# Expert down products in three passes with two partial sums, the row weight applied to the hidden rows, and TensorE's rounds written out

## What was changed

`down` makes three matmuls for a lane instead of five. The two that multiply the same stationary tile by the high and by the low weights become one with 384 columns, which leaves two partial sums of 192 columns side by side in PSUM; each lane has a bank of its own (7, 0, 1). Banks 0 and 1 are also those of `rows`, so lanes 1 and 2 wait for the low parts of the next rows, and `rows` waits for the results of two rounds earlier. ScalarE copies the second partial sum to SBUF (`second_part`), VectorE adds the first (`results`). The weight of the row is multiplied in with the product of gate and up (`weighed_hidden`). VectorE's `low_rows` stands between lanes 1 and 2 of that product instead of behind all three. TensorE's loop over pairs of rounds is written out; expert numbers are loaded for two rounds at a time, behind lane 1 of `up`, where before they were loaded for three at the start of each pair.

```diff
...
-        def down_bank(j, last=False):
-            return bank[6 if last else 4][:, 0:D] if j == 2 else bank[7][:, j * D:(j + 1) * D]
+        def down_bank(j):
+            return bank[(7, 0, 1)[j]][:, 0:2 * D].rearrange("p (w d) -> p w d", w=2)
...
-                wait_apart(pool, s_dest, 2 * i + 2)
+                wait_apart(pool, s_dest, i + 1)
                 for j in range(LANES):
...
-            def results(i, odd, last=False):
-                act.wait_ge(s_dest, 2 * i + 2)
+            def second_part(i, odd):
+                act.wait_ge(s_dest, i + 1)
                 for j in range(LANES):
-                    act.wait_ge(s_dn, LANES * i + (2, 2, 3)[j])
-                    act.activation(ys[:, odd, j, :], down_bank(j, last), ACT.Copy,
-                                   scale=slot_gate[:, odd, j:j + 1]).then_inc(s_ys, 1)
+                    act.wait_ge(s_dn, LANES * i + j + 1)
+                    act.activation(ys[:, odd, j, :], down_bank(j)[:, 1, :], ACT.Copy).then_inc(s_y2, 1)
...
                 if before:
-                    results(i - 1, 1 - odd)
+                    second_part(i - 1, 1 - odd)
                 act.wait_ge(s_hT, i + 1)
...
             shared(3, 0, 1)
-            results(ROUNDS - 1, 0, True)
+            second_part(ROUNDS - 1, 0)
             shared(3, 1, HTILES)
...
                 if not isinstance(i, int) or i >= 2:
-                    dve.wait_ge(s_dest, 2 * i - 2)
+                    dve.wait_ge(s_dest, i - 1)
+                    dve.wait_ge(s_hs, LANES * (i - 1))
                 dve.tensor_copy(kept[:, odd, :, :], xs[:, odd, :, D:ROW]).then_inc(s_kept, 1)
...
+            def weighed_hidden(i, odd, j):
+                dve.wait_ge(s_si, LANES * i + j + 1)
+                dve.scalar_tensor_tensor(out=hs[:, j, :], in0=bank[2 + j][:, HID:2 * HID],
+                                         scalar=kept[:, odd, j, 1:2], in1=sgs[:, j, :], op0=ALU.mult,
+                                         op1=ALU.mult).then_inc(s_hs, 1)
+            def results(i, odd):
+                for j in range(LANES):
+                    dve.wait_ge(s_y2, LANES * i + j + 1)
+                    dve.tensor_tensor(ys[:, odd, j, :], down_bank(j)[:, 0, :], ys[:, odd, j, :],
+                                      ALU.add).then_inc(s_ys, 1)
...
-                for j in range(LANES):
-                    dve.wait_ge(s_si, LANES * i + j + 1)
-                    dve.tensor_tensor(hs[:, j, :], bank[2 + j][:, HID:2 * HID], sgs[:, j, :],
-                                      ALU.mult).then_inc(s_hs, 1)
+                dve.wait_ge(s_kept, i + 1)
+                weighed_hidden(i, odd, 0)
+                weighed_hidden(i, odd, 1)
                 if more:
                     low_rows(i + 1, 1 - odd)
-                dve.wait_ge(s_kept, i + 1)
+                weighed_hidden(i, odd, 2)
                 dve.scalar_tensor_tensor(out=pad[:, odd, :], in0=kept[:, odd, :, 0], scalar=0.0,
...
                     dve.wait_ge(s_st[odd], 16 * LANES * before)
-                dve.tensor_copy(slot_gate[:, odd, :], kept[:, odd, :, 1]).then_inc(s_dest, 1)
                 dve.wait_ge(s_pad, i + 1)
...
                     add_shared(2, (3,), 7)
+                else:
+                    results(i - 1, 1 - odd)
...
                 shared_hidden(3, m)
+                if m == 0:
+                    results(ROUNDS - 1, 0)
                 if m >= HTILES - 2:
...
+            experts = {}
+            def look_up(i, rounds):
+                for k, es in enumerate(experts_of(i, rounds)):
+                    experts[i + k] = es
...
             pe.wait_ge(s_eid, 1)
-            first, = experts_of(0, 1)
+            look_up(0, 1)
             pe.wait_ge(s_dlo, DOWN_CHUNKS)
...
                     pe.wait_ge(s_xl[odd * LANES + j], 16 * pair + 16)
+                if i >= 3:
+                    pe.wait_ge(s_ys, LANES * (i - 2))
                 for j in range(LANES):
...
                     pe.wait_ge(s_xlo, 2 * i + 2)
-                if j == 2 and not (isinstance(i, int) and i == 0):
-                    pe.wait_ge(s_hTc, 2 * i)
                 for n, (x, w) in enumerate(pieces(xst[odd], wgu, bass.ds(e * CHUNK, CHUNK), slice(j * P, (j + 1) * P))):
...
                         pe.wait_ge(s_hTl, 2 * i + 2)
-                    if j == 2 and more:
-                        pe.wait_ge(s_hs, LANES * (i + 1) + 3)
-                    for n, (x, w) in enumerate(pieces(hsT, wdn, bass.ds(es[j] * D, D), slice(j * P, (j + 1) * P))):
-                        mm = pe.matmul(down_bank(j, not more), x, w, start=n == 0, stop=n == 4)
-                    mm.then_inc(s_dn, 1)
-            def round_(i, es, before, more, odd, pair):
-                up(i, 0, es[0], 1 - odd)
-                up(i, 1, es[1], 1 - odd)
+                    elif more:
+                        pe.wait_ge(s_xlo, 2 * i + 4 + j)
+                    tok, cols, both = slice(j * P, (j + 1) * P), bass.ds(es[j] * D, D), down_bank(j)
+                    pe.matmul(both, hsT[:, 0, tok], wdn[:, 0:2, cols], start=True, stop=False)
+                    pe.matmul(both[:, 0, :], hsT[:, 1, tok], wdn[:, 0, cols], start=False, stop=False)
+                    pe.matmul(both, hsT[:, 2, tok], wdn[:, 2:4, cols], start=False, stop=True).then_inc(s_dn, 1)
+            def round_(i, more, odd, pair):
+                up(i, 0, experts[i][0], 1 - odd)
+                up(i, 1, experts[i][1], 1 - odd)
+                if more and i + 1 not in experts:
+                    look_up(i + 1, min(2, ROUNDS - 1 - i))
                 if more:
                     rows(i + 1, odd, pair)
-                up(i, 2, es[2], 1 - odd)
-                if not before:
+                up(i, 2, experts[i][2], 1 - odd)
+                if i == 0:
                     pe.wait_ge(s_shr, 2 * GT + 3)
                     shared_down(2, (3,))
-                if before:
-                    down(i - 1, True, before)
+                else:
+                    down(i - 1, more, experts[i - 1])
                 turn(i)
...
             shared_down(2, (1,))
-            round_(0, first, None, True, 1, 0)
+            round_(0, True, 1, 0)
...
-            def pair_of_rounds(n):
-                e0, e1, e2 = experts_of(2 * n, 3)
-                round_(2 * n + 1, e1, e0, True, 0, n + 1)
-                round_(2 * n + 2, e2, e1, True, 1, n + 1)
-            with pe.Fori(0, (ROUNDS - 3) // 4) as n:
-                pair_of_rounds(2 * n)
-                pair_of_rounds(2 * n + 1)
-            if (ROUNDS - 3) // 2 % 2:
-                pair_of_rounds((ROUNDS - 3) // 2 - 1)
-            e0, e1, e2 = experts_of(ROUNDS - 3, 3)
-            round_(ROUNDS - 2, e1, e0, True, 0, (ROUNDS - 1) // 2)
-            round_(ROUNDS - 1, e2, e1, False, 1, 0)
+            for i in range(1, ROUNDS):
+                round_(i, i < ROUNDS - 1, (i + 1) % 2, (i + 1) // 2)
             shared_up(3, 0)
-            down(ROUNDS - 1, False, e2)
-            pe.wait_ge(s_ys, SLOTS - LANES)
+            down(ROUNDS - 1, False, experts[ROUNDS - 1])
...
```

More of the change, by code:

```diff
@@ L170, in tower @@
         pad = sb("pad", [P, 2, LANES])
-        slot_gate = sb("slot_gate", [P, 2, LANES])
         dest = sb("dest", [P, 2, LANES], I32)
@@ L274, in tower @@
         s_dn = sem("s_dn")
+        s_y2 = sem("s_y2")
         s_ys = sem("s_ys")
```

## What the kernel has to compute

```python
def _L0_ffn_ref(x, router_w, w_gate, w_up, w_down, ws_gate, ws_up, ws_down, sg_w, sg_b):
    probs = jax.nn.softmax(x @ router_w, axis=-1)
    gates, idx = jax.lax.top_k(probs, TOPK_ROUTED)          # 2 of 8 experts
    gates = gates / jnp.sum(gates, axis=-1, keepdims=True)
    n_exp = router_w.shape[1]
    dense_g = jnp.sum(jax.nn.one_hot(idx, n_exp, dtype=x.dtype) * gates[..., None], axis=-2)
    g = jax.nn.silu(jnp.einsum('bsd,edh->bseh', x, w_gate))
    u = jnp.einsum('bsd,edh->bseh', x, w_up)
    expert_out = jnp.einsum('bseh,ehd->bsed', g * u, w_down)
    routed = jnp.einsum('bse,bsed->bsd', dense_g, expert_out)
    shared = jax.nn.silu(x @ ws_gate) * (x @ ws_up) @ ws_down
    alpha = jax.nn.sigmoid(x @ sg_w + sg_b)
    return alpha * shared + (1.0 - alpha) * routed

# B, S, D = 8, 256, 192; 8 experts of hidden size 192, shared hidden size 768
h = _L0_tok_ref(x, mask, W3, W5, W7, ln_gamma, ln_beta)    # three convolutions over one-hot ids, layer norm
h = h + _L0_attn_ref(_layernorm(h), Wq, Wk, Wv, Wo, Wg)    # causal linear attention, 4 heads of 64, gated
h = h + _L0_ffn_ref(_layernorm(h), router_w, w_gate, w_up, w_down, ws_gate, ws_up, ws_down, sg_w, sg_b)
return h
```

## The kernel as it stood

| | |
|---|---|
| time, median of 3 runs | 308.95 us (303.19, 308.95, 309.48) |
| profiled execution, its own time | 308.71 us, span 306.9 us |
| TensorE matmul busy | 278.1 us (91%) |
| VectorE, ScalarE, GpSimd busy | 181.6 (59%), 142.1 (46%), 121.8 us (40%) |
| window of the rounds, 208 to 277 us: TensorE, VectorE, ScalarE busy | 66.92, 40.98, 42.95 us of 69.00, granted clock 1.00 |
| matmuls of `down`, L1339 | 195, 24.3 us busy |
| idle of TensorE before matmuls of `up`, L1321, for issue | 3.5 us |

### One profiled run, no edit

How to read it: one execution, slowest core, us unless ns; L and a number is a source line. 1 busy time by engine, 2 the same in 40 slices (tenths; PEclk the granted TensorE clock), 3 DMA queues, 4 the chain that set the end, 5 groups by cost and what they waited for, 6 DMA issues and landing times.

```text
span 306.9 us, 5606 instructions
## 1 busy us (share of the span) xinstructions
PE 278.1 (91%) x1702; PEld 248.8 (81%) x1703; DVE 181.6 (59%) x535; ACT 142.1 (46%) x321; POOL 121.8 (40%) x136
## 2 busy tenths in 40 slices
PE   1589789999989998999999999789998999999992
PEld 1568688898977896767998988779998999998891
DVE  2755745696888687858446233255575656652275
ACT  3229714956944864346313012135665566654300
POOL 0420552347537373100477777002534543555200
PEclk9999956999999999999999999999999999999997
DMA  6999005003103206000024122322333333211595
GB/s 174 274 243 252 15 11 170 2 0 100 55 1 81 74 2 229 3 2 0 26 82 126 67 78 80 104 65 54 93 100 95 103 91 95 84 55 55 154 327 171
DMA packets 25163, 29.12 MB, mean 95 GB/s; under 512 B 3175, under 2 KB 21178, under 8 KB 25142
## 3 DMA queue, kind: packets, MB, share of 16 engines
q1 hardware_dynamic: 21624, 21.76, 26.2%
q0 software_dynamic: 3408, 7.02, 6.7%
q10 hardware_dynamic: 110, 0.08, 0.1%
HBM read 16.38 MB, written 12.46 MB: 94 GB/s over the span
## 4 chain that ended last, share of the span: by engine, by line
PE 52%; DVE 13%; issue 12%; POOL 10%; DMA 7%; ACT 2%; SPq 2%; POOLq 1%; DVEq 0%; ACTq 0%
PE bank L1321 12%; POOL sorted_x L460 7%; PE bank L1339 7%; PE bank L1127 6%; PE bank L1134 5%; DMA wgu<-routed 3%; PE bank L1102 3%; PE bank L1144 3%; PE bank L1086 3%; PE bank L1189 2%; POOL rstd L398 2%; SPq L380 2%; PE bank L1100 1%; PE bank L1309 1%; DVE xn L695 1%
## 5 line engine op out<-in xcount | busy, mean ns | idle before, releaser
L469 POOL DMA_INDIRECT routed<-ys,dest x39 | 37.9, 973 | 56.5 <-ACT ys L629 27.3
L1189 PE MATMUL bank<-x3t,wgu 128*128 128x512 f32 x240 | 58.9, 399 | 0.0
L1189 PEld LDWEIGHTS bank<-x3t,wgu 128*128 128x128 f32 x240 | 44.5, 188 | 10.5
L460 POOL DMA_INDIRECT sorted_x<-x,pos x32 | 32.6, 1018 | 29.6 <-DVE pos L930 20.2
L583 ACT ACTIVATE sg<-bank 128x512 f32<-128x512 f32 x24 | 14.4, 598 | 50.1 <-PE bank L1189 50.1
L398 POOL TENSOR_TENSOR rstd<-var_eps,half_neg 128x4 f32<-128x4 f32 x12 | 13.2, 1103 | 58.5 <-DVE var_eps L672 58.3
L768 DVE TENSOR_TENSOR hid<-bank,sg 128x512 f32<-128x512 f32 x24 | 16.6, 690 | 32.0 <-ACT sg L583 24.0
L1206 PE MATMUL bank<-wsdn,hid 128*128 128x192 f32 x192 | 32.3, 326 | 0.0
L1206 PEld LDWEIGHTS bank<-wsdn,hid 128*128 128x128 f32 x192 | 31.5, 190 | 0.5
L999 DVE TENSOR_TENSOR hs<-bank,sgs 128x192 f32<-128x192 f32 x39 | 14.0, 358 | 21.8 <-ACT sgs L622 21.3
L411 POOL TENSOR_TENSOR wgu<-stage,wgu 128x768 fp32r<-128x768 f32 x12 | 21.8, 1842 | 11.4 <-DVE xt L702 11.1
(11 more groups left out here) (154 smaller groups left out, 516.4 us busy)
## 6 DMA issues: line engine op xcount, KB each, us to landing
stage<-w_gu_dram SPq DMA_DIRECT2D x12, 384.0 KB, 3.4
sorted_x<-zero SPq DMA_DIRECT2D x1, 3783.0 KB, 21.6
xs<-sorted_x SPq DMA_DIRECT2D x39, 97.0 KB, 2.0
wgu<-routed SPq DMA_DIRECT2D x8, 384.0 KB, 7.4
stage<-w_dn_dram SPq DMA_DIRECT2D x4, 384.0 KB, 4.7
out_dram<-h SPq DMA_DIRECT2D x16, 96.0 KB, 2.1
ids<-windows_dram SPq DMA_DIRECT2D x4, 198.0 KB
routed<-ys,dest POOLq DMA_INDIRECT x39, 2.3
```

The costliest lines, as they stand in the source:

```text
L460: pool.indirect_dma_start(out=sorted_x, out_offset=bass.IndirectOffsetOnAxis(ap=pos[:, k, t:t + 1].bitcast(U32), axis=0), in_=x3[:, t, :], ...
L469: pool.indirect_dma_start(out=routed, out_offset=bass.IndirectOffsetOnAxis(ap=dest[:, odd, j:j + 1].bitcast(U32), axis=0), in_=ys[:, odd, ...
L1189: mm = pe.matmul(bank[2 + 2 * (m % 2) + k][:, :], w, x, start=n == 0, stop=n == 4)
```

## Expected

TensorE was taken to bound the rounds, with issue left between matmuls. Terms: -0.6 (`down`), -3 (expert numbers), +0.6 us (lost lead), sum -3 us or somewhat more; predicted 305.5 us, range 301 to 309.5.

## On the chip

The edit cost 2.8% of the run time.

The kernel after takes 314.6 us (median of 4 runs, 313.08 to 320.44) beside 307.02 us for the kernel before: ratio 1.0275, 95% interval 1.0217 to 1.0333. The profiled execution took 315.22 us, span 313.5 us. It is slower by over 2% and lies outside the predicted range. Some executions of a kernel run in a slower state, whatever the kernel: medians here count every execution, ratios and intervals only the fast ones.

A forecast was written before the change was run, and what follows sets the result against it.

The forecast's parts named there:

- the new adds on VectorE: VectorE in the rounds: three adds a round of about 0.36 us fit, as it is busy 41 of 69 us.
- Three passes: `down`: 0.32 us less a round, eaten by waits for low rows except in the last two, 0.6 us saved.
- stalls, saving and lost lead: `down` in the rounds: 0.6 us saved in the last two, 0.6 us lost as stalls take TensorE's lead.
- Expert numbers: TensorE's register loads: gaps of 3.5 us and slow matmuls of 1.5 us, 5 us; about 3 us go.
- About 3 us of the 5 go: TensorE's rounds: saving expected from moving the loads and dropping the loop, with 0.3 us estimated for a gap inside a round.
- Each of six loads leaves a gap: TensorE ahead of `up`: 0.40 us as a rule, 0.86 at a loop's turn, 1.40 at the first; 3.5 us in sum.
- The strongest way to slower: Rounds: `up` matmuls behind stalls take 2.00 us, low-row waits 0.4 us longer; eleven rounds lose 7 us, 313 us.

## Looking back

### Why the prediction was wrong

The forecast was 305.5 us (301 to 309.5), within 2% the likeliest; the kernel took 314.6 us beside 307.02, ratio 1.0275.

**The step that failed: the new adds on VectorE "fit: it is busy 41 of 69 us".** Busy share said that there was room; it said nothing of what the adds stand behind. The change puts the adds of the down results into VectorE's queue behind the row numbers of the next round, and these wait until the scatters of two rounds before have landed. The scatters in turn wait for adds. Before, ScalarE made the results and waited only for the row numbers of their own round, one round earlier, so scatters had two rounds to land; now row numbers, adds (0.36 us for the first), three scatters (started 1.28 us apart) and a landing (3.04 us after the last one's start) must go round once in each round. That takes 6.75 us. TensorE's round, 5.99 us in mean before, was 6.82 in mean once its lead was used up (230.30 to 271.24; the five rounds ahead took 6.05 to 6.10). This is the main cause of the outcome: with the adds moved ahead of that wait and nothing else touched the kernel took 308.67 us, 0.9936 of the kernel before where the change took 1.0275 of it, and the rounds fell from 82.63 to 77.52 us. The converse holds too: in the kernel before, making ScalarE's scaling wait for the next round's row numbers, one number in one wait, took 322.09 us beside 309.46.

**Why the ring was not seen.** The old and the new order of VectorE have the same wait for the same scatters, and only what stands behind it is new. With one exception of 2.1 us it cost nothing before, so a list of costly waits does not point at it. What prices it stood in the page of the profile before, 2.3 us from the issue of a scatter to its landing; the prediction has no term for it.

**Three passes: the saving is eaten, as predicted, and more.** The arithmetic was right: with no wait in it, `down` took 1.38 us for a forecast 1.39. The waits were foreseen too (lane 1 to start 0.72 us behind lane 0; in the kernel with the scatter wait at the end of the round it was 0.80). What was mis-sized is the start after a wait. It takes 0.13 us from VectorE's end to the first matmul. From the end of the matmul ahead, or of the wait, to its own end that matmul takes 0.44 us instead of 0.18. Of these 0.26 us, 0.16 is length that the matmul ahead covers in a stream, where the record is 0.34 us long; the other 0.10 is a longer record, 0.44. Its weight load starts with it (both at 246.17 in one kernel), where in the stream it starts 0.18 us ahead; whether that is the 0.10 was not tested. `down` ended 2.1 us behind its start instead of 1.77, and a round was 6.05 us instead of 5.65. With the ring gone, the rounds took 3.9 us more (77.52) than in the kernel before with its rounds written out (73.58), where the prediction had 0 for stalls, saving and lost lead together; work moved between VectorE and ScalarE is in this difference too. The Trainium skill's page "TensorE: Matmul & The Clock Gate", section "Step-by-step: what each phase is for", says that in a stream the drain of a matmul is hidden under the next one's fill, and that an isolated one pays for it. These traces agree for the 0.16 us, 0.34 of record against 0.18 in the stream.

**Expert numbers: direction right, size low.** "About 3 us of the 5 go"; with the rounds written out alone 4.5 us went (78.07 to 73.58) and the kernel took 304.94 us, 0.9883 of before. The 0.3 us estimated for a load inside a round is 0: no gap shows behind any set of ten matmuls, and the first gap shrank from 1.40 to 0.12 us. "Each of six loads leaves a gap" was misread, without harm to the sum: five leave one, 3.5 us together, and the last leaves none (the chain goes on at 266.61) though its ten matmuls take 1.97 us.

**The sum.** From the first round to the last: -4.5 us for the rounds written out, +3.9 for the three passes with their banks and waits, +5.1 for the ring, 4.6 together (78.07 to 82.63); behind the rounds the ring adds 2.4 us more (28.48 to 30.91), as the last down products wait 2.1 us for VectorE's queue. The kernel before had 29.69 us there, and 28.58 with its rounds written out. That makes 113.54 - 107.76 = 5.8 us from the first round on. The two profiled executions differ by 0.8 us more ahead of the rounds, in code that did not change, which makes the 6.6 us between their spans; the medians are 7.6 us apart, and the last 1 us is between executions and has no cause shown.

**The strongest way to slower gave 313 us, and half of its mechanism occurred.** It had the ten matmuls behind each stall at 2.00 us. In the kernel with the scatter wait at the end of the round, where each round stalls, they took 1.74 to 1.78 us; that the six transposes between let TensorE's queue gain its lead again is a reading, not shown. It also had `down` 0.4 us longer than reckoned in eleven rounds, and that nearly held: 2.1 us instead of 1.77. But that half, without the ring and set against what the written-out rounds gave back, left the time at that of the kernel before (308.67 beside 309.46 us). The forecast had no ring in it, so that its 313 came near to 314.6 is chance.

**What the passes cost in themselves is settled only in part.** With the scatter wait at the end of VectorE's round and lanes 1 and 2 in the banks of the up products the kernel took 304.51 us and its rounds 73.31, where five matmuls a lane took 73.58 in the old kernel with its rounds written out; three passes still save next to nothing there, as lane 2 starts 0.20 us later than in a stream, waiting for its hidden row, and takes 0.44 us. Five matmuls a lane in place of three, with the waits for low rows kept, made a round 6.15 us instead of 6.05, so the wide matmuls are not what slows it. An arrangement in which no lane waits was not tried.

### What to carry to other kernels

Before work is moved to another engine, write down that engine's queue with every wait in it, and ask of each wait ahead of the new place whether it depends, however far round, on the new work's result; count in how many rounds the ring has to close. A busy share answers none of it. And when a change shortens matmuls but adds a wait between them, count the delay from the end of the matmul ahead and add one matmul at its full length, even where that delay is near nothing. Load registers behind matmuls that are already queued rather than where a round begins.

### What was not expected of the hardware

- A wait that the chain shows as 0.04 us in a stream of 384-column matmuls costs about 0.3 us: the matmul behind it is charged 0.44 us instead of 0.17 to 0.18 (246.17 beside 245.67, with lanes 1 and 2 in the banks of the up products). By the starts it is 0.20 us late, and the next one 0.1 more.
- Loading the expert numbers of two rounds into registers in the middle of a round, with the loop written out, left no gap on TensorE. Loading those of three rounds at a round's start left 0.40 us or more five times out of six, and 0.25 us more in the ten matmuls behind each time.
- From the start of a round's last scatter to the row numbers that wait for it 2.3 to 3.8 us pass (2.34 at 269.74, 3.76 at 228.37 in the kernel after), while its own record is 0.97 us long.
